# Graph attention on Trainium2: the first products of chunk 0 in plain fp32, with the calls of all engines in another order

## What was changed

The first products of chunk 0 take x and W as loaded, in plain fp32, one product in place of three. The two rounded copies of x of chunk 0 and their buffers, calls and semaphores are gone. The products use the PSUM banks 3, 0, 1, 2 in place of 0, 1, 2, 0. `a_spread` does all products with the high part of a first, and waits for the low part only then. The warming product behind product 2 and most of those around `a_spread` are gone. W is still split for chunks 1 to 3, with the split of head 3 at a later place. The lists of calls of all engines but the DMA queue's stand in another order up to the end; what is left out below is such reordering alone, and the removal of the unused `warm_scores`.

```diff
--- before.py
+++ after.py
@@ -99,7 +99,6 @@
         att0T = sb("att0T", [T, HD, P])
         Y_hi, Y_lo = sb("Y_hi", [FT, HD, ROWS], F32R), sb("Y_lo", [FT, HD, ROWS], F32R)
 
-        xT0_hi, xT0_lo = sb("xT0_hi", [FT, ROWS], F32R), sb("xT0_lo", [FT, ROWS], F32R)
         h_full = sb("h_full", [HD, OT * ROWS])
@@ -117,7 +116,7 @@
 
 
 
-        XW_BANKS = (0, 1, 2, 0)
+        XW_BANKS = (3, 0, 1, 2)
@@ -133,7 +132,7 @@
         g1_out, g2_out = sem("g1_out"), sem("g2_out")
         wsplit_hi, wsplit_lo, wosplit_hi, wosplit_lo = sem("wsplit_hi"), sem("wsplit_lo"), sem("wosplit_hi"), sem("wosplit_lo")
         xsplit_hi, xsplit_lo = sem("xsplit_hi"), sem("xsplit_lo")
-        xt0_hi_s, xt0_lo_s, xw_done, xw_out = (sem(n) for n in ("xt0_hi", "xt0_lo", "xw_done", "xw_out"))
+        xw_done, xw_out = sem("xw_done"), sem("xw_out")
@@ -357,44 +356,44 @@
             w_low(0)
             w_low(1)
             w_low(2)
+            zeros()
+            wo_low(0)
+            wo_low(1)
+            x_low(1)
+            spread_late_f2(3)
+            wo_low(2)
+            h_low(0, 0)
+            wo_low(3)
+            h_low(0, 1)
+            less_max(3)
             w_low(3)
-            wo_low(0)
-            zeros()
-            wo_low(1)
-            spread_late_f2(3)
-            x_low(1)
-            h_low(0, 0)
-            wo_low(2)
-            h_low(0, 1)
             h_low(0, 2)
-            less_max(3)
-            wo_low(3)
             h_low(0, 3)
             spread_late_f2(4)
             x_low(2)
             h_low(1, 0)
             h_low(1, 1)
             h_low(1, 2)
...
@@ -453,10 +452,6 @@
                 for odd in range(2):
                     for b in range(2):
                         copy(att0_part(0, odd, b), att_psum(0, odd)[:, :, :, b * N:(b + 1) * N]).then_inc(pt_first[0], 1)
-
-            def xt_high():
-                act.wait_ge(s_xt[0], 16)
-                copy(xT0_hi, xT[:, 0]).then_inc(xt0_hi_s, 1)
 
             def xw_copy(h):
                 act.wait_ge(xw_done, h + 1)
@@ -575,118 +570,117 @@
 
 
             act.dma_start(a_sb, a_rows).then_inc(s_arow, 16)
-            w_high(0)
-            xt_high()
-            w_high(1)
-            w_high(2)
-            w_high(3)
             xw_copy(0)
             score_weights_copy()
+            w_high(0)
+            w_high(1)
             xw_copy(1)
+            w_high(2)
             scores_low(0)
             wo_high(0)
             scores_low(1)
             exp_1(0)
             exp_1(1)
             x_high(1)
+            wo_high(1)
+            wo_high(2)
+            xw_copy(2)
+            xw_copy(3)
             pt_copy()
-            xw_copy(2)
-            wo_high(1)
-            xw_copy(3)
+            wo_high(3)
             exp_1(2)
-            wo_high(2)
+            w_high(3)
+            h_exps(0, 0)
+            h_ramp(0, 0)
+            h_exps(0, 1)
+            pt_high(2, 0)
+            h_high(0, 0)
+            pt_high(2, 1)
+            h_ramp(0, 1)
+            h_exps(0, 2)
+            h_ramp(0, 2)
+            h_high(0, 1)
+            h_exps(0, 3)
+            h_high(0, 2)
+            h_ramp(0, 3)
+            y_high(1, 0)
+            exp_1(3)
+            y_high(1, 1)
             x_high(2)
-            h_exps(0, 0)
-            h_exps(0, 1)
-            h_ramp(0, 0)
-            pt_high(2, 0)
-            pt_high(2, 1)
-            h_high(0, 0)
-            h_exps(0, 2)
-            h_ramp(0, 1)
-            h_ramp(0, 2)
...
@@ -826,10 +820,6 @@
                 for odd in range(2):
                     for b in range(2):
                         v_.tensor_copy(att0_part(1, odd, b), att_psum(1, odd)[:, :, :, b * N:(b + 1) * N]).then_inc(pt_first[1], 1)
-
-            def xt_low():
-                dve.wait_ge(xt0_hi_s, 1)
-                v_.tensor_sub(xT0_lo, xT[:, 0], xT0_hi.bitcast(F32)).then_inc(xt0_lo_s, 1)
 
             def pt_low(u, odd):
 
@@ -1002,7 +992,6 @@
             split_a()
             mask()
             score_weights_v(0)
-            xt_low()
             score_weights_v(1)
             score_weights_v(2)
             f_copy(0)
@@ -1012,14 +1001,14 @@
             spread_f2(2)
             maxima_1(0)
             maxima_1(1)
+            sums_1(0)
             scores_1(2)
-            sums_1(0)
             inverse_z1(0)
             leaky_1(2)
+            sums_1(1)
             scale_1(0)
+            inverse_z1(1)
             maxima_1(2)
-            sums_1(1)
-            inverse_z1(1)
             scale_1(1)
             less_max_1(2)
             pt_copy()
...
@@ -1171,13 +1160,16 @@
 
 
                 pe.wait_ge(s_const_v, 3)
+                pe.wait_ge(arow_hi, 1)
+                for h in range(HD - 1):
+                    for w in range(2):
+                        j = h * 2 + w
+                        mm(ps[:, h, w * O:(w + 1) * O], pick[:, j:j + 1].broadcast_to([P, P]), a_hi, start=w == 0, stop=False)
                 pe.wait_ge(arow_lo, 1)
                 for h in range(HD - 1):
-                    for a in (a_hi, a_lo):
-                        for w in range(2):
-                            j = h * 2 + w
-                            ins = mm(ps[:, h, w * O:(w + 1) * O], pick[:, j:j + 1].broadcast_to([P, P]), a, start=a is a_hi and w == 0,
-                                     stop=a is a_lo and w == 1)
+                    for w in range(2):
+                        j = h * 2 + w
+                        ins = mm(ps[:, h, w * O:(w + 1) * O], pick[:, j:j + 1].broadcast_to([P, P]), a_lo, start=False, stop=w == 1)
                     ins.then_inc(arow_done, 1)
 
             def score_weights_last():
@@ -1196,6 +1188,8 @@
 
                     pe.wait_ge(scorew_out, HD - 1)
                     pe.wait_ge(scorew_last_out, 1)
+                if TERM_BANKS[c] == XW_BANKS[0]:
+                    pe.wait_ge(xw_out, 1)
                 pe.wait_ge(s_xt[c], 16)
                 for t in range(T):
                     k = TERM_COLS[c] + t * HD * 2
@@ -1236,24 +1230,21 @@
 
             def first_product(h):
 
-                pe.wait_ge(wsplit_lo, h + 1)
-                pe.wait_ge(xt0_lo_s, 1)
-                if h < HD - 1:
-                    pe.wait_ge(scorew_out, h + 1)
-                else:
-                    pe.wait_ge(xw_out, 1)
+                pe.wait_ge(s_w[h], 16)
+                pe.wait_ge(s_xt[0], 16)
+                if h:
+
+                    pe.wait_ge(scorew_out, h)
                 for t in range(T):
                     place = ps[:, XW_BANKS[h], t * O:(t + 1) * O]
                     for ft in range(FT):
-                        n = slice(t * P, (t + 1) * P)
-                        mm(place, xT0_hi[:, ft, n], W_hi[:, h, ft], start=ft == 0, stop=False)
-                        mm(place, xT0_hi[:, ft, n], W_lo[:, h, ft], start=False, stop=False)
-                        ins = mm(place, xT0_lo[:, ft, n], W_hi[:, h, ft], start=False, stop=ft == FT - 1)
+                        ins = mm(place, xT[:, 0, ft, t * P:(t + 1) * P], W_raw[:, h, ft], start=ft == 0, stop=ft == FT - 1)
                 ins.then_inc(xw_done, 1)
 
             def first_attend(t, h):
 
-                pe.wait_ge(xw_out, HD if h == 0 else h + 1)
+
+                pe.wait_ge(xw_out, min(h + 2, HD))
                 pe.wait_ge(*pt_read(t))
                 pe.wait_ge(s_zero, 2)
                 if h == HD - 1:
@@ -1430,173 +1415,165 @@
                     mm(ps[:, 3, 0:P], block_ones, block_ones, start=True, stop=True)
 
 
-            warm_early(1)
-            warm_scores(1)
-            warm_scores(1)
-            warm_early(1)
-            warm_early(1)
+            warm_early(4)
             a_spread()
             warm_early(1)
-            warm_early(1)
-            warm_early(1)
-            warm_scores(1)
             first_product(0)
+            first_product(1)
             score_weights_last()
-            first_product(1)
             score_terms(0)
             score_terms(1)
             score_spread(0)
             score_spread(1)
             score_spread(2)
             first_product(2)
-            warm_scores(1)
+            first_product(3)
+            att_transpose(0)
             score_terms(2)
-            att_transpose(0)
-            first_product(3)
             att_transpose(1)
             score_terms(3)
-            first_attend(0, 1)
             first_attend(0, 0)
             first_attend(1, 0)
+            first_attend(0, 1)
+            first_attend(0, 2)
             first_attend(1, 1)
-            first_attend(0, 2)
+            att_transpose(2)
+            score_spread(3)
             first_attend(1, 2)
-            att_transpose(2)
             first_attend(0, 3)
-            score_spread(3)
             first_attend(1, 3)
             project_high(0, 0, 0)
+            attend(1, 0, 0)
             project_high(0, 1, 0)
-            attend(1, 0, 0)
+            project_low(0, 0, 0)
             project_low(0, 1, 0)
```

(199 more changed lines are left out.)

99 lines of the change are left out of this document (33 added, 66 removed).

## What the kernel has to compute

```python
def _gat_heads(x, adj, W, a):
    """Multi-head dense GAT layer. x: [B,N,F], W: [H,F,O], a: [H,2O] -> [B,H,N,O]."""
    O = W.shape[-1]
    Wh = jnp.einsum('bnf,hfo->bhno', x, W)
    f1 = jnp.einsum('bhno,ho->bhn', Wh, a[:, :O])
    f2 = jnp.einsum('bhno,ho->bhn', Wh, a[:, O:])
    e = f1[:, :, :, None] + f2[:, :, None, :]
    e = jnp.where(e > 0, e, LEAKY_ALPHA * e)
    e = jnp.where(adj[None, None] > 0, e, NEG_INF)
    attn = jax.nn.softmax(e, axis=-1)
    return jnp.einsum('bhnm,bhmo->bhno', attn, Wh)
...
h = jax.nn.elu(_gat_heads(enc_inputs, adj, W_heads, a_heads))
h = jnp.transpose(h, (0, 2, 1, 3)).reshape(B, N, -1)
out = _gat_heads(h, adj, W_out[None], a_out[None])[:, 0]
out = jax.nn.elu(out)
ffn = jnp.maximum(out @ w1 + b1, 0.0) @ w2 + b2
y = ffn + out
mu = jnp.mean(y, axis=-1, keepdims=True)
var = jnp.var(y, axis=-1, keepdims=True)
return (y - mu) / jnp.sqrt(var + LN_EPS) * ln_gamma + ln_beta
...
x = _layernorm(x + _L0_gnn_ref(x, adj, ...), axis=-1)
```

## Baseline

| what | us |
|---|---|
| median of 3 runs | 109.41 |
| lowest and highest | 109.35, 109.65 |
| span of the profiled execution, slowest core | 108.1 |
| spans of the 8 cores | 106.3 to 108.1 |
| TensorE busy, matmuls | 98.5 (91%) |
| VectorE busy | 82.9 (77%) |
| ScalarE busy | 79.7 (74%) |
| GpSimd busy | 57.8 (53%) |

### Profiler output for the unedited kernel

How to read it: one execution, slowest core, us unless ns; L and a number is a source line. 1 busy time by engine, 2 the same in 40 slices (tenths; PEclk the granted TensorE clock), 3 DMA queues, 4 the chain that set the end, 5 groups by cost and what they waited for, 6 DMA issues and landing times. The chain is left out here.

```text
span 108.1 us, 2085 instructions; the slowest of 8 cores (106.3 to 108.1 us)
## 1 busy us (share of the span) xinstructions
PE 98.5 (91%) x702; PEld 91.1 (84%) x702; DVE 82.9 (77%) x247; ACT 79.7 (74%) x168; POOL 57.8 (53%) x51
## 2 busy tenths in 40 slices
PE   4599999999999999999999999999999999899600
PEld 4599996999699999799999999999999998669300
DVE  3469347986899779799693599793997789987991
ACT  4244329799998989899359999878798766838860
POOL 4064406439789899659403559952078771056000
PEclk9999999999999999999999999999999999999995
DMA  2989999997000000000000000000000002000025
GB/s 33 263 165 331 262 314 318 329 356 297 24 0 6 3 0 0 0 6 0 0 0 0 0 0 6 0 0 0 0 9 3 0 0 100 0 0 0 6 108 183
DMA packets 3195, 8.44 MB, mean 78 GB/s; under 512 B 360, under 2 KB 624, under 8 KB 2928
## 3 DMA queue, kind: packets, MB, share of 16 engines
q1 hardware_dynamic: 3168, 8.29, 24.9%
q10 hardware_dynamic: 16, 0.01, 0.1%
HBM read 7.25 MB, written 1.05 MB: 77 GB/s over the span
## 5 line engine op out<-in xcount | busy, mean ns | idle before, releaser
L327 POOL TENSOR_TENSOR h_lo<-h_full,h_hi 128x512 fp32r<-128x512 f32 x16 | 21.1, 1324 | 18.9 <-ACT h_hi L405 17.5
L1316 PE MATMUL ps<-Wo_hi,h_hi 128*128 128x256 f32 x64 | 17.0, 292 | 0.2 <-ACT h_hi L405 0.2
L1317 PE MATMUL ps<-Wo_lo,h_hi 128*128 128x256 f32 x64 | 16.3, 282 | 0.0
L1289 PE MATMUL ps<-Y_hi,W_hi 128*128 128x256 f32 x48 | 12.7, 292 | 0.0
L1316 PEld LDWEIGHTS ps<-Wo_hi,h_hi 128*128 128x128 f32 x64 | 12.1, 188 | 0.4 <-issue 0.4
L847 DVE SCALAR_TENSOR_TENSOR h_full<-h_full,ps 128x512 f32<-128x512 f32 x16 | 10.8, 683 | 2.0 <-ACT h_full L485 1.7
L1290 PE MATMUL ps<-Y_hi,W_lo 128*128 128x256 f32 x48 | 12.2, 281 | 0.0
L1317 PEld LDWEIGHTS ps<-Wo_lo,h_hi 128*128 128x128 f32 x64 | 12.1, 189 | 0.1
L1322 PE MATMUL ps<-Wo_hi,h_lo 128*128 128x256 f32 x64 | 11.8, 289 | 0.0
L480 ACT ACTIVATE h_full<-ps 128x512 f32<-128x512 f32 x16 | 9.4, 595 | 3.1 <-PE ps L1297 3.0
L485 ACT ACTIVATE h_full<-h_full,ones 128x512 f32<-128x512 f32 x16 | 11.4, 721 | 0.2
(11 more groups left out here) (141 smaller groups left out, 287.4 us busy)
## 6 DMA issues: line engine op xcount, KB each, us to landing
place_x<-in_x_nodes SPq DMA_DIRECT2D x3, 512.0 KB, 13.2
place_xT<-in_x_cols SPq DMA_DIRECT2D x4, 256.0 KB, 9.3
place_Wo<-in_W_out SPq DMA_DIRECT2D x1, 1024.0 KB, 10.1
xr<-in_x_rows SPq DMA_DIRECT2D x1, 1024.0 KB, 18.1
place_W<-in_W SPq DMA_DIRECT2D x3, 256.0 KB, 5.4
out<-xr SPq DMA_DIRECT2D x3, 256.0 KB, 2.0
w_sb<-in_w SPq DMA_DIRECT2D x1, 512.0 KB, 13.9
rows_sb<-in_rows SPq DMA_DIRECT2D x1, 384.0 KB, 14.3
```

What stands on the lines that cost most here:

```text
L327: g_.tensor_sub(h_lo[:, h], h_full[:, h], h_hi[:, h].bitcast(F32)).then_inc(h_lo_s, 1)
L1289: mm(place, W_hi[:, h, ft, o], Y_hi[:, ft, h], start=ft == 0 and ot == 0, stop=False)
L1316: mm(place, h_hi[:, h, n], Wo_hi[:, h * OT + i], start=h == 0 and i == 0, stop=False)
L1317: mm(place, h_hi[:, h, n], Wo_lo[:, h * OT + i], start=False, stop=False)
```

## Forecast, written ahead of the run

TensorE, hardly resting from 5 to 94 us, and ScalarE around 21 to 30 us were taken as the bound. TensorE's terms summed to +0.1 us, less waiting gave -0.6: -0.5 us, so 108.9 us, range 107.8 to 110.2.

## Measured

New time over old: 1.186, so slower.

The kernel after takes 129.64 us (median; 128.78 to 130.46), the kernel before 109.64 us in the same comparison: ratio 1.186 (95% interval 1.178 to 1.195). Medians here are of all executions, while ratios and intervals leave out those in which one die ran slower than the other or the time stood out. The forecast was 108.9 us, in a range of 107.8 to 110.2.

A forecast was written before the change was run, and what follows sets the result against it.

The forecast's parts named there:

- The step that failed: All calls from the first projections on: same work in a similar order, effect of the new order on small gaps zero.
- The terms on TensorE: First products and spread of a on TensorE: +1.5 - 0.9 - 0.2 - 0.3 = +0.1 us.
- The price of a plain head: First products of chunk 0: a plain fp32 head estimated at 1.8 us, four heads 7.2 us, adding 1.5 us.
- the earlier start of the first product: Product 0 starts about 1.8 us sooner; at half pace until about 9.3 us, worth 0.9 us of full-pace work.
- The gain ahead of the first projections: ScalarE starts its exponentials of chunk 0 earlier, so TensorE waits 0.6 us less ahead of the first projections.
- The strongest rival named: Whole 1.5 us stays on TensorE, full pace comes no sooner, later calls open gaps: 110.3 us; chance of slower 0.28.

## Looking back

### Why the prediction was wrong

**The step that failed.** The prediction priced what the change does to the first products, and counted the new order of all other calls as zero ("the work is the same in a similar order"). The new order is the main cause of the loss. With the plain products alone and the old order the kernel took 109.43 us against 109.14 (ratio 1.006); with the new order alone and the rounded products it took 126.82 us (ratio 1.163), of the 129.64 us of the whole change. The kernel with the new order alone also kept the new PSUM banks, the two-part spread of a and the missing warming products. They are not the cause as far as the runs show: with them in place and only three calls put back (below), TensorE reached the first projections when it did before.

**How an order costs 20 us when no engine gets more work.** Three things add up.

1. *VectorE is held up behind GpSimd.* When a GpSimd instruction that reads two tiles in SBUF was under way, VectorE instructions of some kinds didn't finish before it in these traces. In the kernel after, the subtraction of 0.69 us took 2.85 us beside GpSimd's subtraction for x of chunk 1, and the minimum of 0.43 us took 3.26 us beside its addition of beta; TensorE stood for 1.66 and 3.80 us behind them. With only these two GpSimd calls at their old places both instructions were short again (0.68 and 0.43 us), both waits were gone, and the kernel took 124.5 us. The Trainium skill, page "SBUF — State Buffer", section "Who interferes with whom", states that VectorE and GpSimd share a port pair as an exclusive lock, taken by `tensor_scalar` in a two-port mode and by `tensor_tensor` with both inputs in SBUF. By that rule both rows are what is to be expected, and the traces agree: these two kinds were held, and so was a `scalar_tensor_tensor` with both inputs in SBUF (1.8 in place of 0.69 us beside a GpSimd subtraction), while instructions with one input from PSUM kept their 0.69 and 1.22 us beside the same addition in the kernel before.

2. *The clock fell to half behind idle or narrow stretches.* On core 3, which never went to 0.81, it was 0.51 from 12 to 18 us, behind 12 products of 2 and 8 columns in one row (24 records), and 0.59 from 66 to 70 us, behind the wait of 3.8 us. Before, a block of wide products stood between the narrow ones. Putting the 4 narrowest back between the first products of heads 0 and 1 took the early one away on all eight cores of the profiled execution, and the kernel took 126.3 us, 3.3 us less; between cores at the same level of the clock the gain was 1 to 2 us. The Trainium skill, page "TensorE: Matmul & The Clock Gate", section "What's actually happening", has the clock at 1.2 GHz when idle and 2.4 GHz when busy; the 0.50 and the 1.00 here are these levels.

3. *On several cores the clock went to 0.81 and stayed.* This costs about 6 us: in one and the same execution, with the two GpSimd calls back, six cores at 0.96 or more took 115.0 to 116.2 us and two at 0.81 took 121.8 and 123.5. In no execution of the kernel before and none with the plain products alone was any core there. Nor was any core with the new order alone and the rounded products: it came only where the plain products met the new order. With the two GpSimd calls and the narrow products at their old places all eight cores stayed off it, and the kernel took 118.3 us. But that kernel ran on another chip than the experiments that show the level, so it isn't shown that the order took it away.

Those three calls are about 12 of the 20 us. The other 8 us lie mostly in the order behind the first projection: with the old order up to there, the new one behind it and the addition of beta back, the kernel took 117.67 us (ratio 1.079), at full clock. There VectorE was still busy for 87.8 us, against 81.7 us with the same instructions in the old order, so some 6 us of holding up remain. They lie in instructions of the same kinds, such as five on 128 x 2 elements that took 4.6 us in place of 2.3, one of them 3.2 us beside the addition of beta. TensorE stood idle for 13.8 us of the span there, against 8.7 us in the old order (core 3). That the held instructions make most of this is argued from these sums, not shown by a run.

**The terms on TensorE.** The price of a plain head, 1.8 us, was right: a block of 8 records takes 1.8 us from its start to the next one's. The start was misjudged. The prediction let TensorE run at half pace until 9.3 us and so counted the earlier start of the first product, that of head 0, at half its length. In the trace of before only core 1, the slowest, runs so until then. Its six warming records took 1.48 us; on cores 2, 3, 4, 6 and 7 the same six took 0.83 us, on core 3 for example:

```profile
6.27 0.83 PE L1413 MATMUL ps<-block_ones 128*128 128x128 f32 x6
```

On core 3 that product began at 7.76 us before and at 6.07 us now, so 1.7 us at the full pace. The plain products of heads 0 and 1 were done at 9.7 us, and the narrow products that followed came before their score weights, with a wait of 0.53 us between them and half the clock behind. The earlier start was taken as a gain of the kernel and was none.

**The gain ahead of the first projections.** The prediction expected ScalarE's chain to start earlier and TensorE to reach the projections 0.6 us sooner. As changed, it reached them at 31.9 us on core 3, against 27.4 before. With the three calls mended it reached them at 26.5 to 29.3 us, in the median of the eight cores at 27.3, against 27.4 in the kernel before (27.1 to 29.1). So even there the 0.5 us that the prediction summed up to didn't come; it is 0.1 us, within the spread of the cores. With the plain products alone and the old order the median was 27.9 us, so the new order of the first part, mended, made up for about what the plain products cost.

**The strongest rival named was too weak.** The slower end that the prediction named was 110.3 us, from small gaps at an unchanged clock. It had no term for an instruction that takes four to eight times as long beside another engine's, and none for the clock. The page before held the hint: the clock at full speed in every slice and TensorE busy for 10.00 of 10.00 us is a state that a wait can end, and the range had nothing for that side.

### What to carry to other kernels

When a change reorders the calls, lay the long GpSimd instructions of the trace beside the VectorE calls that will now run next to them: a 5 us addition off the critical path set TensorE back by 3.8 us, and on VectorE even an instruction on two columns waited for its end. Keep narrow products apart with wide ones where TensorE runs at the full clock, and read the granted clock of each core before any other row: the wait of 3.8 us was paid again with a clock of 0.59 in the 4 us behind it, while waits of 1.0 us in the kernel of 117.67 us had the full clock behind them. A new order should be tried apart from the change that it comes with: here one was worth 0.3 us and the other 18.

### What the runs showed of the hardware that was not expected

The level of 0.81 came to neighbouring cores in pairs (0 and 1, 2 and 3, 4 and 5, 6 and 7). With the old order up to the first projection and the new one behind it, cores 4 and 5 were at 0.81 in one execution while the six others were not:

```profile
core 3: 119.9 us, clock 0.961
core 4: 124.4 us, clock 0.815
core 5: 124.9 us, clock 0.818
core 6: 119.0 us, clock 0.959
```

The Trainium skill, page "TensorE: Matmul & The Clock Gate", section "Seeing it yourself", describes a limiter that takes a whole die to 13/16 of the clock once three of its cores run dense matmuls. The level agrees (0.81). The rest doesn't: all eight cores of the kernel before keep running matmuls (91% of the span on the slowest one) and stay at a mean clock of 0.978 or more in the profiled execution, and here two of the four cores of a die were at it. The measurement decides.

What calls it stays open. On core 4 of that execution it began in the twelfth microsecond:

```profile
11.00:12.00 1.00, 1.00 (x10) 0.94 (x9) 0.00 (x0) 0.52 (x1) 0.32 (x1) 0.96 0.91 270
12.00:20.00 8.00, 7.91 (x40) 6.47 (x40) 5.41 (x14) 4.22 (x13) 3.04 (x3) 0.81 0.99 321
```

Up to about 27 us this kernel makes the same calls on every engine as the one with the plain products alone, in which no core was ever at this level. So what calls it can't be only what stands ahead of it in the same execution. With the GpSimd addition of beta, which comes some 45 us later, moved back, the level was gone in all four executions; but they ran on another chip, so the chip may be what took it away. A state carried over from the execution before would fit as well. No run tested either.
